# Reordered start and hub work, and an f16 first product for the second sample, in a graph-layer kernel

### What does this kernel compute?

```python
def _gc(x, adj, W, b):
    deg = adj.sum(axis=2, keepdims=True)
    deg = jnp.where(deg == 0, jnp.ones_like(deg), deg)
    h = x @ W.T + b
    return jnp.einsum('bij,bjh->bih', adj / deg, h)

h = jnp.maximum(_layernorm(x, axis=-1), 0.0)
# graph g: _construct_adj(h^T): top-9 of the outer product of the column means, first dropped,
# made symmetric, ones on the diagonal
h1 = jax.nn.relu(_gc(swapaxes(h, 1, 2), g, adj, b1))
h2 = _gc(h1, g, adj, b2)
out = x + swapaxes(h2, 1, 2)
```

### What does the change do?

The load of the first x tile is issued ahead of the adjacency. The first sample's first product uses unscaled, transposed weights `w_raw` (the factor goes into `sc1_raw`), and the scaled weights are made later. The second sample's first product is done in three f16 products. The scale values move from GpSimd to VectorE, the excess and hub value of the first two samples from ScalarE and GpSimd to VectorE, and half of the first sample's hub columns from GpSimd to ScalarE. The orders of all engines change.

```diff
+        w_raw = sb("w_raw", [P, KT, S])
+        sc1_raw = sb("sc1_raw", [P, 1])
...
-        PE_ORDER = (("bias",), ("warm", 6), ("weights",), ("bound_row",), ("warm", 7),
-                    ("gemm1_k0", 0, 0, 0), ("gemm1_k0", 0, 1, 1), ("bound_all",),
-                    ("gemm1_k1", 0, 0, 0), ("gemm1_k1", 0, 1, 1), ("colsum", 0),
-                    ("gemm1_k0", 1, 0, 2), ("gemm1_k1", 1, 0, 2), ("colsum", 1),
-                    ("gemm1_k0", 1, 1, 0), ("colsum", 2), ("colsum", 3), ("gemm1_k1", 1, 1, 0), ("sums",),
-                    ("gemm1_k0", 2, 0, 1), ("gemm1_k0", 2, 1, 2), ("gemm1_k1", 2, 0, 1), ("gemm1_k1", 2, 1, 2),
+        PE_ORDER = (("bias",), ("warm", 6), ("weights_raw",), ("warm", 13),
+                    ("gemm1_k0", 0, 0, 0), ("gemm1_k0", 0, 1, 1), ("weights",), ("bound_row",),
+                    ("gemm1_k1", 0, 0, 0), ("gemm1_k1", 0, 1, 1), ("bound_all",), ("colsum", 0),
+                    ("gemm1_k0", 1, 0, 2), ("gemm1_k0", 1, 1, 0), ("colsum", 1),
+                    ("gemm1_k1", 1, 0, 2), ("gemm1_k1", 1, 1, 0), ("colsum", 2), ("colsum", 3),
+                    ("gemm1_k0", 2, 0, 1), ("gemm1_k0", 2, 1, 2), ("sums",), ("gemm1_k1", 2, 0, 1), ("gemm1_k1", 2, 1, 2),
...
-        PRODUCT1_F32 = (0, 1)
+        PRODUCT1_F32 = (0,)
+        HUB_VALUE_ON_DVE = (0, 1)
+        HUBS_OF_ACT = 4
+        PRODUCT1_RAW = (0,)
+        def product1_scale(n, m):
+            return sc1_raw[:, 0:1] if n in PRODUCT1_RAW else sc1[:, m, 0:1]
...
+            load(*TILES[0])
             sp.dma_start(adj_sb[:, :, :], adj.rearrange("(m p) s -> p m s", p=P)).then_inc(in_adj, 16)
-            for n in range(B):
-                load(n)
+            for tile in TILES[1:]:
+                load(*tile)
...
# GpSimd
             w_split()
-            scales()
-            add_bias2(0, 0)
-            add_bias2(0, 1)
...
             gather(pool, pool.tensor_copy, hubs[1], 1)
+            add_bias2(1, 0)
             hubs[0] = hub_registers(pool, 0)
             hubs += [hub_registers(pool, n) for n in (2, 3)]
-            hub_values(0)
+            gather(pool, pool.tensor_copy, hubs[2], 2)
             set_hubs_f32(0, hubs[0])
-            gather(pool, pool.tensor_copy, hubs[2], 2)
-            hub_values(1)
+            add_bias2(0, 0)
...
# ScalarE
-            weights_scaled()
-            weights_back()
             std_dev(0, 0)
+            weights_raw_back()
             h_tile(0, 0)
             std_dev(0, 1)
+            weights_scaled()
             std_dev(1, 0)
             h_tile(0, 1)
             std_dev(1, 1)
+            weights_back()
             h_tile(1, 0)
...
             h_tile(3, 1)
+            set_aside(1, 0)
+            colsum_back()
             h_high(3, 0)
             h_high(3, 1)
-            colsum_back()
-            set_aside(1, 0)
-            set_aside(1, 1)
             q_values()
-            gather(act, lambda dst, src: nc.scalar.activation(dst, src, ACT.Copy), hub_registers(act, 0), 0)
+            hubs0 = hub_registers(act, 0)
+            gather(act, lambda dst, src: nc.scalar.activation(dst, src, ACT.Copy), hubs0, 0)
+            set_aside(2, 1)
             g_tile(0, 0)
             g_tile(0, 1)
-            excess(0)
             g_tile(1, 0)
+            set_hubs_f32(0, hubs0)
             g_tile(1, 1)
             excess(1)
-            set_aside(3, 0)
             set_aside(3, 1)
...
# VectorE
             norm(*LAST)
             set_aside(0, 1)
+            set_aside(1, 1)
+            scales()
             rank()
             doubts()
-            add_bias2(1, 0)
-            add_bias2(1, 1)
+            set_aside(2, 0)
             bias1(0)
-            set_aside(2, 0)
             bias1(1)
+            excess(0)
+            hub_excess_of_mean(0)
             add_q(0, 0)
             add_q(0, 1)
-            set_aside(2, 1)
+            hub_value(0)
+            bias1(2)
+            set_aside(3, 0)
             g_high(1, 0)
             g_high(1, 1)
             g_low(1, 0)
             g_low(1, 1)
-            bias1(2)
+            hub_excess_of_mean(1)
+            hub_value(1)
+            output(0, 0, (0,))
             bias1(3)
...
             output(1, 0)
-            output(1, 1)
             g_low(3, 0)
             g_low(3, 1)
+            output(1, 1)
```

More of the change, by code:

```diff
@@ L160, in adjacency_gnn_kernel @@
         w_ready = sem("w_ready")
+        w_raw_transposed = sem("w_raw_transposed")
+        w_raw_ready = sem("w_raw_ready")
         x_in = [[[sem(f"x_in{n}_{k}")] for k in range(KT)] for n in range(B)]
@@ L193, in adjacency_gnn_kernel @@
         s_gq = [sem(f"g_with_q_ready{k}") for k in range(KT)]
+        s_u = [sem(f"hub_value_ready{n}") for n in range(B)]
+        s_uchain = sem("dve_hub_value_chain")
         s_hubset = [sem(f"hub_columns_set{n}") for n in range(B)]
@@ L318, in _, with load @@
         def _(sp):
[L319 to L325, removed]
+            def load(n, k):
+                sp.dma_start(x_sb[:, n, k, :], x[n, k * P:(k + 1) * P, :]).then_inc(x_in[n][k][0], 16)
+            load(*TILES[0])
             sp.dma_start(adj_sb[:, :, :], adj.rearrange("(m p) s -> p m s", p=P)).then_inc(in_adj, 16)
-            for n in range(B):
-                load(n)
+            for tile in TILES[1:]:
+                load(*tile)
             stores = 0
@@ L397, in bound @@
                                    ALU.max, ALU.max).then_inc(s_bound, 1)
[L399 to L409, removed]
             def h_high(n, k):
@@ L431, in hub_values @@
                 link(ins)
-                if n in PRODUCT2_F32:
-                    return
                 link(pool.tensor_copy(u_split[:, n, 0, :, 0], u2[:, n]))
@@ L440, in set_hubs_f32 @@
                     pool.wait_ge(s_gq[m], 1)
-                for v in columns:
+                pool.wait_ge(s_u[n], 1)
+                for v in columns[HUBS_OF_ACT:]:
                     ins = pool.tensor_copy(g_f32[:, n, :, bass.ds(v, 1)], u2[:, n].rearrange("p (m o) -> p m o", o=1))
@@ L449, in set_hubs @@
                     pool.wait_ge(s_glo[n][m], 1)
+                if n in HUB_VALUE_ON_DVE:
+                    pool.wait_ge(s_u[n], 1)
                 for v in columns:
@@ L502, in weights_scaled, with weights_raw_back @@
                                          ).then_inc(s_wscaled, 1)
+            def weights_raw_back():
+                act.wait_ge(w_raw_transposed, 1)
+                nc.scalar.activation(w_raw[:, :, :].rearrange("p k s -> p (k s)"), ps_ring[2][:, 1], ACT.Copy
+                                     ).then_inc(w_raw_ready, 1)
             def weights_back():
                 act.wait_ge(w_transposed, 1)
-                nc.scalar.activation(w_t32[:, :, :].rearrange("p k s -> p (k s)"), ps_ring[0][:, 0], ACT.Copy
+                nc.scalar.activation(w_t32[:, :, :].rearrange("p k s -> p (k s)"), ps_ring[2][:, 1], ACT.Copy
                                      ).then_inc(w_ready, 1)
@@ L559, in g_tile, with set_hubs_f32 @@
                 nc.scalar.activation(g_f32[:, n, m], g_f32[:, n, m], ACT.Relu, bias=bq[:, n, m:m + 1],
-                                     scale=sc1[:, m, 0:1], accum_out=g_sum[:, n, m:m + 1]
+                                     scale=product1_scale(n, m), accum_out=g_sum[:, n, m:m + 1]
                                      ).then_inc(s_g[n][m], 1)
+            def set_hubs_f32(n, columns):
+                act.wait_ge(s_u[n], 1)
+                for m in range(KT):
+                    act.wait_ge(s_gq[m], 1)
+                for v in columns[:HUBS_OF_ACT]:
+                    ins = nc.scalar.activation(g_f32[:, n, :, bass.ds(v, 1)],
+                                               u2[:, n].rearrange("p (m o) -> p m o", o=1), ACT.Copy)
+                ins.then_inc(s_hubset[n], 1)
             def excess(n):
@@ L567, in excess @@
                     nc.scalar.activation(gt[:, n, m], hub_p[:, n, m], ACT.Relu, bias=bq[:, n, m:m + 1],
-                                         scale=sc1[:, m, 0:1], accum_out=gt_sum[:, n, m:m + 1]
+                                         scale=product1_scale(n, m), accum_out=gt_sum[:, n, m:m + 1]
                                          ).then_inc(s_excess[n], 1)
@@ L596, in _ @@
             h_tile(3, 1)
+            set_aside(1, 0)
+            colsum_back()
             h_high(3, 0)
             h_high(3, 1)
-            colsum_back()
-            set_aside(1, 0)
-            set_aside(1, 1)
             q_values()
-            gather(act, lambda dst, src: nc.scalar.activation(dst, src, ACT.Copy), hub_registers(act, 0), 0)
+            hubs0 = hub_registers(act, 0)
+            gather(act, lambda dst, src: nc.scalar.activation(dst, src, ACT.Copy), hubs0, 0)
+            set_aside(2, 1)
             g_tile(0, 0)
             g_tile(0, 1)
-            excess(0)
             g_tile(1, 0)
+            set_hubs_f32(0, hubs0)
             g_tile(1, 1)
             excess(1)
-            set_aside(3, 0)
             set_aside(3, 1)
```

(128 more changed lines are left out.)

### What did one profiled run look like?

One profiled execution on the slowest core, in us unless ns is written; L12 is line 12 of the kernel. 1 busy time (PEld: TensorE's weight loads), 2 busy tenths in 40 slices (PEclk: granted clock), 3 DMA queues, 4 the chain that ended last, 5 costly groups with the idle time before them and its releaser, 6 DMA issues.

```text
span 73.1 us, 1148 instructions; the slowest of 8 cores (70.4 to 73.1 us)
## 1 busy us (share of the span) xinstructions
PE 61.0 (83%) x282; PEld 30.2 (41%) x282; DVE 54.1 (74%) x154; ACT 46.6 (64%) x90; POOL 34.1 (47%) x107
## 2 busy tenths in 40 slices
PE   0089951999999999999999999999999998499400
PEld 0088941434434433446444444442443442245200
DVE  4762769993999999089999879626699999946600
ACT  1604317188099769999859999269999999400000
POOL 5004180000791799999470399988645502300000
PEclk9999998579999999999999999999999999999999
DMA  0678979897100000000000000000150694297650
GB/s 0 189 99 265 325 231 334 289 325 318 70 0 9 0 0 0 0 0 0 0 4 4 0 0 0 0 0 0 70 226 0 280 399 182 101 390 261 237 178 12
DMA packets 3026, 8.77 MB, mean 120 GB/s; under 512 B 324, under 2 KB 840, under 8 KB 3016
## 3 DMA queue, kind: packets, MB, share of 16 engines
q1 hardware_dynamic: 2864, 8.52, 34.8%
q10 hardware_dynamic: 152, 0.13, 0.5%
HBM read 4.46 MB, written 4.19 MB: 118 GB/s over the span
## 4 chain that ended last, share of the span: by engine, by line
PE 33%; DVE 21%; issue 14%; ACT 12%; DMA 9%; POOL 4%; SPq 1%; POOLq 1%; DVEq 0%; ACTq 0%
PE ps_ring L1067 20%; DMA x_sb<-x 9%; PE ps_ring L1094 7%; PE ps_cs L1035 5%; ACT g_f L559 5%; DVE h_f L853 5%; DVE g_split L844 3%; ACT gt L567 3%; POOL hub_p L312 2%; ACT h_f L526 2%; DVE x_sb L823 2%; DVE stats L722 2%; DVE rank_idx L781 2%; ACT g_split L575 1%; POOL g_split L451 1%
## 5 line engine op out<-in xcount | busy, mean ns | idle before, releaser
L1067 PE MATMUL ps_ring<-h_f,w_t 128*128 128x512 f32 x32 | 16.6, 661 | 2.3 <-ACT h_f L526 2.3
L1094 PE MATMUL ps_ring<-g_split,w_t 128*128 128x512 f16 (+1 forms) x78 | 16.0, 362 | 1.3 <-POOL g_split L451 1.3
L853 DVE SCALAR_TENSOR_TENSOR h_f<-ps_ring,sc,x_sb 128x512 f32<-128x512 f32 (+1 forms) x17 | 11.3, 711 | 1.8 <-PE ps_ring L1094 1.7
L722 DVE BATCH_NORM_STATS2 stats<-x_sb 128x6 f32<-128x512 f32 x16 | 10.8, 679 | 1.9 <-DMA x_sb<-x 1.9
L559 ACT ACTIVATE g_f<-g_f,bq,sc 128x1024 f32<-128x1024 f32 x8 | 9.8, 1229 | 2.8 <-DVE bq L807 2.8
L1094 PEld LDWEIGHTS ps_ring<-g_split,w_t 128*128 128x128 f16 x78 | 7.4, 97 | 10.0 <-issue 2.6
L526 ACT ACTIVATE h_f<-x_sb,nmr,rstd 128x1024 f32<-128x1024 f32 x8 | 9.9, 1237 | 1.7 <-DVE nmr L755 1.3
L1067 PE MATMUL ps_ring<-h_split,w_t 128*128 128x512 f16 x48 | 10.5, 379 | 0.0
L1067 PEld LDWEIGHTS ps_ring<-h_f,w_t 128*128 128x128 f32 x32 | 6.3, 211 | 9.9 <-issue 9.9
L419 POOL TENSOR_TENSOR h_split<-h_f,h_split 128x1024 f16<-128x1024 f32 x4 | 8.5, 2133 | 0.2
L844 DVE SCALAR_TENSOR_TENSOR g_split<-g_f,q,g_split 128x1024 f16<-128x1024 f32 x6 | 7.4, 1278 | 0.7 <-ACT g_split L575 0.7
(11 more groups left out here) (98 smaller groups left out, 72.8 us busy)
## 6 DMA issues: line engine op xcount, KB each, us to landing
x_sb<-x SPq DMA_DIRECT2D x8, 512.0 KB, 11.8
out<-h_f SPq DMA_DIRECT2D x6, 512.0 KB, 2.7
out<-h_f SPq DMA_DIRECT2D x3, 256.0 KB, 3.1
adj_sb<-adj SPq DMA_DIRECT2D x1, 256.0 KB, 3.1
out<-h_f SPq DMA_DIRECT2D x1, 128.0 KB, 2.7
out<-h_f ACTq DMA_DIRECT2D x1, 128.0 KB, 3.0
bias_rows<-b ACTq DMA_DIRECT2D x2, 1.0 KB
```

The costliest lines, as they stand in the source:

```text
L722: c.mark(V.bn_stats(stats[:, n, k, hf], x_sb[:, n, k, hf * HALF:(hf + 1) * HALF]))
L853: V.scalar_tensor_tensor(result[:, n, m, cols], place(n, m, cols), sc2[:, m:m + 1], x_sb[:, n, m, cols], ALU.mult, ALU.add).then_inc(s_o[n ...
L1067: ins = MM(unit("gemm1", n, m)[:, hf], w[:, m * P:(m + 1) * P], src[:, hf * HALF:(hf + 1) * HALF], start=k == 0 and z == 0, stop=k == KT - ...
L1094: ins = MM(place(n, m, cols), w[:, m * P:(m + 1) * P], src[:, cols], start=z == 0, stop=z == len(terms) - 1)
```

### What were the times without the change?

| | us |
|---|---|
| time, median of 3 runs | 74.9 (74.83 to 74.91) |
| the profiled execution's own time | 74.96 |
| its span, slowest core (3) | 73.1 |
| spans of the 8 cores | 70.4 to 73.1 |
| TensorE busy | 61.0 (83%) |
| VectorE busy | 54.1 (74%) |
| ScalarE busy | 46.6 (64%) |
| GpSimd busy | 34.1 (47%) |
| granted clock of core 3, 12.4 to 22.0 us | 0.83, else 0.99 to 1.00 |

### What happened to the run time?

The kernel now needs 2.1% more time.

The changed kernel takes 76.47 us (median of 10 runs, 75.92 to 77.44); the kernel before took 74.87 us beside it. The ratio is 1.021 (95% interval 1.018 to 1.025): slower by 1.6 us, and outside the range of the prediction. Some executions of every kernel here fall into a slower state, with a lower clock on some cores, so every ratio here is taken over the undisturbed runs alone.

What follows compares the result with a forecast made beforehand. After start-up TensorE was taken to bound the kernel, with hub work beside it almost without slack. Second product 1.0 us earlier plus 1.1 us from the fourth sample's wait made 2.1 us, so 72.8 us, between 71.2 and 74.6 us.

Steps and rivals of the forecast that it cites:

- The first products start about 2.5 us earlier: TensorE's start: first x tile ahead of the adjacency lands at 5 to 5.5 us instead of 7.8, products about 2.5 us earlier.
- The second sample's first product in f16 saves 2.1 us of TensorE: TensorE, second sample's first product: eight f32 products (7.4 us) become 24 f16 products (5.3 us), 2.1 us less.
- GpSimd reaches the second sample's hub columns around 36.5 us, and the first sample's second product starts at about 43 us, 1 us earlier: Hub chain: two more GpSimd splits (6.4 us) and later scaled weights hold back part of TensorE's possible 4.6 us gain.
- The fourth sample's wait of 1.29 us mostly vanishes: TensorE's wait for the fourth sample's hub columns: 1.29 us should mostly vanish, as later hub biases and fourth split come sooner.
- The other side: GpSimd 2 us late, 75.6 us: Late weights and splits make GpSimd finish 2 us later, every hub step slips, 75.6 us; chance of slower 0.11.

### Why was the prediction wrong?

The forecast was 72.8 us (71.2 to 74.6) from 74.9; measured were 76.47 beside 74.87 us, slower by 2.1%.

**The cause.** The six small scale operations were moved from GpSimd to VectorE, right ahead of the ranking of the column sums, which gives the hub columns. Those of them with two columns stand still for as long as a 2.1 us subtraction of GpSimd runs beside them: one took 2.10 instead of 0.2 us on every core of the changed kernel, and the ranking started at 30.8 to 33.3 us instead of 28.6 to 31.2, 2.2 us later in the median. The first sample's second product followed it by 12.9 us in both kernels, so it was 2.2 us late as well.

The change had a second loss, in ScalarE's order. It makes the fourth sample's high parts, from which GpSimd makes the low parts, only behind copies that wait for the ranking. GpSimd idled 3.45 us for them, and TensorE waited 1.4 us for low parts and 2.36 us for the first sample's hub columns. This order used up what the other moves gained between the ranking and the second product: with the high parts ahead of the copies and one-column scales that stretch was 11.4 us.

With the scales written in one-column form alone, none was held and the second product started 1.0 us earlier; the ratio to the kernel before went from 1.021 to 1.013 (75.48 us), two intervals that touch. With the high parts also put back ahead of the copies it was 0.987 (73.54 us). That is 3.4% or about 2.6 us (1.021 - 0.987 of 74.9), more than the whole loss. Putting only the high parts back made it worse, 78.09 us, since three operations were then held instead of one.

The Trainium skill, SBUF — State Buffer, section "SBUF: two separate sides", states that VectorE and GpSimd share one pair of SBUF ports by an exclusive lock, held for a whole instruction, and that a VectorE operation in a two-port mode needs it. The Trainium skill, VectorE: DVE Perf Modes, section "What auto-detection actually checks", ties that mode to a single source and a destination in SBUF whose outermost non-unit sizes are both even or equal. The runs agree with the lock and show where it strikes here: 128x2 was held for up to 2.17 us, 128x1 ran at 0.2 us beside the same subtraction.

**Step by step.**

- *The first products start about 2.5 us earlier.* The first x tile did land early, and VectorE began on it at 4.6 to 4.7 us on four cores (6.8 to 7.9 us before). But the first product came only 1.3 us earlier in the median (12.1 to 10.8 us), in traces of five variants with the same loads only 0.3 to 0.7 us earlier (11.4 to 11.8 us), and about 1 us later on cores 5 and 7. There the biases, behind which TensorE's and VectorE's lists stand, landed at 6.07 and 5.46 us instead of 3.7, and a fixed list of warm-up products (3.65 us) had to run out first. On core 1 VectorE began 2.1 us earlier and ended its statistics at 26.0 us after the change and 26.1 before: the row maximum that had been done while it waited for x now stood between the tiles, and it waited 0.5 us for the second one. The early tile still paid, 0.7 to 1.3 us: with the adjacency first again the ratio was 1.045.
- *The second sample's first product in f16 saves 2.1 us of TensorE.* It saved 1.8 us: 3.07 + 2.76 us instead of 3.70 and twice 1.98 us. It brought nothing, as TensorE was not what ended last ahead of the second products.
- *GpSimd reaches the second sample's hub columns around 36.5 us, and the first sample's second product starts at about 43 us, 1 us earlier.* This is the step that failed. GpSimd got there at 40.47 us on the slowest core and at 38.0 to 40.3 us on the others, and the second product started 2.2 us later in the median (42.1 to 44.25 us). Two terms were missing. I had summed GpSimd's own work and put VectorE's scales and ScalarE's new order at nothing. The held scale operation cost 1.9 us ahead of the ranking, and the order 1.5 us behind it. The diff shows both moves; only the delay of one engine by the other was not to be read off any duration. With both mended GpSimd was there at 35.2 to 36.8 us, as forecast, but the second product started at 42.0 us, no earlier than before (42.1). The comparison with before was misread as well: GpSimd had been there at 35.83 us on core 3, so 36.5 us was later, not hardly earlier.
- *The fourth sample's wait of 1.29 us mostly vanishes.* This came true: it went to 0.43 us, and from the start of the second products to the end of the last TensorE took 23.5 instead of 24.6 us on the five cores at full clock. It is also nearly the whole gain of the variant that took 73.54 us.
- *The other side: GpSimd 2 us late, 75.6 us.* That is the form that the loss took, GpSimd late and every hub step slipping, by a different road: not the weights but high parts that came late. It was given too small a chance.
- *Not in the sum at all:* after the holes three of eight cores ran the first sample's second product at the lower clock, 8.80 instead of 7.11 us. The fourth sample's wait vanished there, and 1.1 of the 1.7 us were left at the end of the last product (24.6 us in place of 23.5). In the profiled execution these were not the slowest cores: 5 and 7, with the late biases, ran at full clock. I had also summed on core 3 of the kernel before, the one core with such a stretch at the start (5.26 us for four products, 3.67 us on the others).

What stays open: what clock losses alone cost in the measured time of the slowest core, since they fall on different cores from run to run, and how much of the early tile's worth the late biases take back. Biases ahead of the tile and a shorter warm-up list were not tried.

### What carries over to other kernels?

A move of small work to another engine is priced by what runs beside it there, not by its own duration: look up which engine holds shared ports in that stretch, and keep tiny VectorE operations in one-column form where GpSimd is in long subtractions. When a chain crosses engines with fixed orders, walk it through every list once with the new order; a saving on TensorE is worth nothing while the first wait of TensorE is for that chain. An order can be harmful alone and a gain beside another change: the same order of ScalarE cost 78.1 us with one form of the scales and 73.5 us with the other.

### What did the runs show of the hardware?

- A two-element-wide VectorE operation on f32 in SBUF took 1.56 to 2.17 us when it started behind a GpSimd subtraction of 128x1024, and ended within 0.05 us of that; with one column it took 0.14 to 0.21 us beside the same subtraction. In the changed kernel the two-element operation that started 0.03 to 0.09 us ahead of the subtraction took 0.22 us. VectorE's copies out of PSUM (2.35 us for two) and its statistics (0.68 us for 512 columns) kept their length beside the same subtractions.
- Two 1 KB transfers issued on another queue at the same time as the first x tile landed at 4.0 to 6.1 us, varying by core; with the 256 KB adjacency ahead of the tile they were there by 3.6 to 3.9 us. The Trainium skill, DMA: Bandwidth & Descriptors, section "Issuing engines are not separate DMA queues", says that transfers of different issuing engines run on the same 16 engines and interleave; the traces agree.
- After the same wait of 2.36 us and nearly the same busy time of TensorE ahead of it (4.66 and 4.67 of 8 us) core 0 kept the clock of 2.4 GHz, and core 2 fell to 1.2 GHz in between 45 and 49 us. The product that ran there took 8.80 instead of 7.11 us.
